# A megakernel of retention and experts: the roots and first scales are queued ahead of the result's store, the third tile's front is moved, and banks are reassigned

## The diff under test

SyncE's function scales(s) is split into store_roots(s) and load_scale(s, j), and these are put elsewhere in its list. Projection, transposition and v of tile 2 go from the start into step 0, with what VectorE, ScalarE and GpSimd do for them. The state updates and outputs of tile 1 use bank1 and bank2 and not banks of h_ps, and the first router's output uses bank0. The pieces in which W1 is centred alternate between y_ps and bank0.

```diff
         def chunk_bank(s, c):
-            return (h_bank[2], h_bank[3])[c] if s == 1 else (bank1[:], bank2[:])[c]
+            return (bank1[:], bank2[:])[c]
+
+        def route_bank(s):
+            return bank0[:] if s == 0 else bank1[:]
...
+        def piece_bank(i):
+            return bank0[:] if i in (2, 4) else y_ps[:]
...
-            def scales(s):
+            def store_roots(s):
                 sp.wait_ge(root_t_ready, s + 1)
...
                 sp.wait_ge(root_stored, DMA * (s + 1))
-                if s == 1:
+
+            def load_scale(s, j):
+                if j == 0 and s == 1:
                     sp.wait_ge(piece_low, PIECES)
                     sp.wait_ge(w2_low, 4)
...
+                elif j == 0 and s >= 2:
+                    sp.wait_ge(act_s_ready, EXPERTS * (s - 1))
+                elif j == 1 and 1 <= s and s + 1 < TILES:
+                    sp.wait_ge(av_done, s + 2)
+                elif j >= 2:
+                    sp.wait_ge(act_s_ready, EXPERTS * s + 2 * j - 3)
...
-            scales(0)
+            store_roots(0)
+            load_scale(0, 0)
+            load_scale(0, 1)
             for f in range(TILES):
-                if f >= 1:
-                    store(f - 1)
+                load_scale(f, 2)
+                load_scale(f, 3)
                 if f + 4 < TILES:
                     load(f + 4)
                     load_transposed(f + 4)
                 if f + 1 < TILES:
-                    scales(f + 1)
+                    store_roots(f + 1)
+                    load_scale(f + 1, 0)
+                    load_scale(f + 1, 1)
+                if f >= 1:
+                    store(f - 1)
...
 # TensorE's list, start
             route(0)
-            project_qk(2)
+            state_updates(1)
             center_piece(2)
-            transpose_k(2)
             center_piece(3)
+            w1_product(0, 0)
             center_piece(4)
+            outputs_within(1, (0, 1))
             transpose_roots(0)
-            w1_product(0, 0)
-            state_updates(1)
-            project_v(2)
-            outputs_within(1, (0, 1, 2, 3))
+            w1_product(0, 1)
+            outputs_within(1, (2, 3))
             outputs_before(1)
-            w1_product(0, 1)
...
 # ScalarE's list, start
-            copy_k(2)
-            mask_q(2)
             high_piece(2)
             high_piece(3)
             high_piece(4)
             copy_roots(0)
-            copy_v(2)
-            high_qk()
             high_second()
             copy_o(1)
-            high_x_t(3)
+            mask_q(2)
+            copy_k(2)
+            high_qk()
...
 # TensorE's slots of a step; the same condition falls away in the lists of VectorE and ScalarE
                 if a < TILES:
-                    if f >= 1 and n == 1:
+                    if n == 1:
                         project_qk(a)
-                    if f >= 1 and n == 3:
+                    if n == 3:
                         transpose_k(a)
-                    if f >= 1 and n == 4:
+                    if n == 4:
                         project_v(a)
...
 # GpSimd's list, start
             root_shares(0)
+            pool.wait_ge(combine_ready, 1)
             low_piece(2)
             low_piece(3)
             low_piece(4)
             root_variance(2, 0)
+            low_second()
             low_qk()
-            low_second()
-            low_x_t(3)
```

More of the change, by code:

```diff
@@ L247, in scales @@
                 sp.wait_ge(root_stored, DMA * (s + 1))
-                if s == 1:
+            def load_scale(s, j):
+                if j == 0 and s == 1:
                     sp.wait_ge(piece_low, PIECES)
                     sp.wait_ge(w2_low, 4)
[L251 to L260, removed]
+                elif j == 0 and s >= 2:
[4 more added lines that the diff above has]
+                    sp.wait_ge(act_s_ready, EXPERTS * s + 2 * j - 3)
+                part = slice(j * row // PARTS, (j + 1) * row // PARTS)
+                sp.dma_start(scale[:, s % 2].rearrange("p e n -> p (e n)")[:, part],
+                             scratch[s % 2, part].partition_broadcast(P)).then_inc(scale_loaded[s % 2][j], DMA)
             def store(s):
@@ L304, in w1_product @@
                     pe.wait_ge(piece_low, 1)
+                    pe.wait_ge(attn_ready, PAIRS + 2)
+                elif u == 1:
                     pe.wait_ge(attn_ready, 2 * PAIRS)
-                elif u == 1:
-                    pe.wait_ge(o_t_ready, 2)
                 else:
@@ L357, in center_piece @@
                     pe.wait_ge(w1_loaded, DMA)
-                    pe.wait_ge(piece_whole, 2)
+                    pe.wait_ge(logits_ready, 1)
                 else:
-                    pe.wait_ge(piece_whole, i)
+                    pe.wait_ge(piece_whole, i - 1)
                 whole = wg_in if i == 0 else w1_in[:, 2 * i - 2:2 * i].rearrange("p e h -> p (e h)")
-                pe.matmul(y_ps[:, 0:whole.shape[1]], cst[:, C_CENTER:C_CENTER + P], whole,
+                pe.matmul(piece_bank(i)[:, 0:whole.shape[1]], cst[:, C_CENTER:C_CENTER + P], whole,
                           start=True, stop=True).then_inc(piece_done, 1)
@@ L371, in project_qk @@
                 else:
-                    pe.wait_ge(o_t_ready, 1 if s == 2 else s)
+                    pe.wait_ge(o_t_ready, s)
+                    pe.wait_ge(root_t_ready, s - 1)
                     if s == 2:
-                        pe.wait_ge(k_d_ready, 1)
-                    else:
-                        pe.wait_ge(root_t_ready, s - 1)
+                        pe.wait_ge(piece_whole, 1 + PIECES)
                 if s < 3:
@@ L444, in state_updates @@
                 elif s == 1:
-                    pe.wait_ge(attn_ready, 2 * PAIRS)
+                    pe.wait_ge(x_hi_ready, 1)
                 else:
@@ L487, in project_out @@
                     pe.wait_ge(second_loaded, DMA)
-                elif s == 1:
-                    pe.wait_ge(logits_ready, 1)
                 pe.wait_ge(o_t_ready, s + 1)
@@ L503, in route @@
                 pe.wait_ge(x_sum_ready, s + 1)
-                pe.wait_ge(x_hi_ready, s + 1)
                 if s == 0:
                     pe.wait_ge(piece_whole, 1)
+                else:
+                    pe.wait_ge(x_hi_ready, s + 1)
                 for g in range(GROUPS):
-                    last = pe.matmul(bank1[:, EXPERTS * g:EXPERTS * (g + 1)], x_sum[:, s % SUM_RING, P * g:P * (g + 1)],
+                    last = pe.matmul(route_bank(s)[:, EXPERTS * g:EXPERTS * (g + 1)], x_sum[:, s % SUM_RING, P * g:P * (g + 1)],
                                      wg_whole[:], start=True, stop=True)
@@ L514, in transpose_roots @@
                 if s == 0:
-                    pe.wait_ge(piece_whole, 1 + PIECES)
+                    pe.wait_ge(piece_whole, PIECES)
                 else:
@@ L685, in shift_logits @@
                 dve.wait_ge(router_done, s + 1)
-                l_ps = bank1[:, 0:GROUPS * EXPERTS].rearrange("p (g e) -> p g e", e=EXPERTS)
+                l_ps = route_bank(s)[:, 0:GROUPS * EXPERTS].rearrange("p (g e) -> p g e", e=EXPERTS)
                 nc.vector.tensor_reduce(top[:], l_ps, AX_X, ALU.max).then_inc(top_ready, 1)
@@ L798, in _ @@
             spread_roots(0)
-            decay_q(2)
-            decay_k(2)
-            statistics(2, 0)
             mask_updates(1)
             scan_states(1)
+            statistics(2, 0)
             for f in range(TILES):
@@ L810, in _ @@
                     statistics(p, 1)
-                if f >= 1 and a < TILES:
+                if a < TILES:
                     decay_q(a)
@@ L866, in high_piece @@
                 hi, whole = (w[:, 2 * i - 2:2 * i].rearrange("p e h -> p (e h)") for w in (w1_hi, w1_in))
-                nc.scalar.copy(hi, y_ps[:])
-                nc.scalar.copy(whole, y_ps[:]).then_inc(piece_whole, 1)
+                nc.scalar.copy(hi, piece_bank(i))
+                nc.scalar.copy(whole, piece_bank(i)).then_inc(piece_whole, 1)
             def high_second():
@@ L997, in _ @@
                 square(u + 5)
-                if 1 <= f and a + 1 < TILES:
+                if a + 1 < TILES:
                     high_x_t(a + 1)
```

## The computation

```python
x = x + retention(layernorm(x) @ Wq, layernorm(x) @ Wk, layernorm(x) @ Wv) @ Wo   # 8 heads, chunks of 64
z = layernorm(x)
top_w, top_i = top_k(softmax(z @ Wg), 2)                  # two of 8 experts
top_w = top_w / (top_w.sum(-1) + 1e-8)
combine = sum(one_hot(top_i) * top_w)                     # tokens x experts
h = square(relu(einsum("td,edh->teh", z, W1)))            # hidden 256
x = x + einsum("te,ted->td", combine, einsum("teh,ehd->ted", h, W2))
```

## Where the time went without the edit

| what | before |
|---|---|
| median of 3 runs (lowest, highest) | 327.1 us (326.84, 328.75) |
| the profiled execution: its time, its span | 328.22 us, 326.4 us |
| TensorE (PE) busy | 289.1 us, 89% |
| VectorE (DVE) busy | 222.1 us, 68% |
| GpSimd (POOL) busy | 205.2 us, 63% |
| ScalarE (ACT) busy | 178.7 us, 55% |
| mean granted TensorE clock | 0.953 |

### Profiler output for the unedited kernel

The page is one execution under the profiler, slowest core; times in us unless marked ns, Lnnn a source line. Parts: engine busy times, 40 slices in busy tenths (PEclk is TensorE's granted clock), DMA queues, the critical chain, the costliest instruction groups (busy, mean ns, idle before and its releaser), DMA issues.

```text
span 326.4 us, 8935 instructions
## 1 busy us (share of the span) xinstructions
PE 289.1 (89%) x3662; PEld 225.1 (69%) x3662; DVE 222.1 (68%) x569; ACT 178.7 (55%) x257; POOL 205.2 (63%) x165
## 2 busy tenths in 40 slices
PE   8996848899999949999699977999799969995995
PEld 5662637678877838778487756877587758873784
DVE  2858517996689355992769808695679738983784
ACT  2445354556756337563583628746484547572872
POOL 3027385977966917769378655679588636570643
PEclk9999768999999977999899997999999997998999
DMA  7354230313110351004410061101520052005201
GB/s 240 103 159 133 65 134 2 132 59 122 50 37 4 100 193 54 14 2 141 154 65 2 20 210 67 66 2 43 188 66 2 4 173 89 33 4 186 104 0 64
DMA packets 13577, 26.80 MB, mean 82 GB/s; under 512 B 1120, under 2 KB 6624, under 8 KB 13536
## 3 DMA queue, kind: packets, MB, share of 16 engines
q1 hardware_dynamic: 13536, 26.23, 24.5%
HBM read 24.00 MB, written 2.23 MB: 80 GB/s over the span
## 4 chain that ended last, share of the span: by engine, by line
PE 48%; issue 18%; POOL 16%; DMA 6%; DVE 5%; ACT 3%; SPq 2%; POOLq 1%; DVEq 0%; ACTq 0%
POOL act_lo L1058 14%; PE h_ps L320 6%; PE y_ps L335 5%; PE y_ps L341 5%; PE h_ps L321 5%; PE h_ps L322 5%; PE y_ps L336 4%; DMA scale<-scratch 4%; DMA scratch<-combine_t 2%; PE bank L468 2%; DVE x_all L678 2%; PE bank L401 2%; PE bank L499 1%; PE bank L508 1%; PE bank L480 1%
## 5 line engine op out<-in xcount | busy, mean ns | idle before, releaser
L1058 POOL TENSOR_TENSOR act_lo<-act_f,act_hi 128x512 fp32r<-128x512 f32 x112 | 145.3, 1319 | 78.9 <-ACT act_f L944 78.6
L752 DVE SCALAR_TENSOR_TENSOR act_s<-h_ps,scale 128x1024 f32<-128x1024 f32 x64 | 77.9, 1218 | 62.3 <-DMA scale<-scratch 47.7
L939 ACT ACTIVATE act_hi<-act_s 128x1024 fp32r<-128x1024 f32 x64 | 67.8, 1060 | 69.4 <-DVE act_s L752 69.2
L944 ACT ACTIVATE act_f<-act_s 128x1024 f32<-128x1024 f32 x64 | 66.8, 1044 | 0.0
L320 PE MATMUL h_ps<-x_hi,w_lo 128*128 128x512 f32 x128 | 56.1, 438 | 6.0 <-DVE act_s L752 4.0
L335 PE MATMUL y_ps<-act_hi,w_lo 128*128 128x512 f32 x128 | 55.9, 436 | 0.0
L321 PE MATMUL h_ps<-x_lo,w_hi 128*128 128x512 f32 x128 | 52.2, 408 | 0.0
L336 PE MATMUL y_ps<-act_hi,w_hi 128*128 128x512 f32 x128 | 52.2, 407 | 0.0
L322 PE MATMUL h_ps<-x_hi,w_hi 128*128 128x512 f32 x128 | 52.1, 407 | 0.0
L341 PE MATMUL y_ps<-act_lo,w_hi 128*128 128x512 f32 x128 | 41.8, 409 | 0.1
L320 PEld LDWEIGHTS h_ps<-x_hi,w_lo 128*128 128x128 f32 x128 | 25.4, 198 | 12.8 <-DVE act_s L752 4.5
(11 more groups left out here) (125 smaller groups left out, 412.0 us busy)
## 6 DMA issues: line engine op xcount, KB each, us to landing
scale<-scratch SPq DMA_DIRECT2D x32, 512.0 KB, 3.8
x_t_in<-x_tr SPq DMA_DIRECT2D x8, 256.0 KB, 4.2
x_all<-x SPq DMA_DIRECT2D x8, 256.0 KB, 4.1
out<-out_sb SPq DMA_DIRECT2D x8, 256.0 KB, 2.0
scale<-w SPq DMA_DIRECT2D x1, 768.0 KB, 5.0
cst<-constants SPq DMA_DIRECT2D x1, 417.0 KB, 5.0
cst<-constants SPq DMA_DIRECT2D x1, 256.0 KB, 2.8
scale<-w SPq DMA_DIRECT2D x1, 256.0 KB, 5.9
```

Source lines behind the costliest of these rows:

```text
L752: nc.vector.scalar_tensor_tensor(out=act_s[:, u % 2], in0=h_ps[:, u % 2], scalar=0.0, in1=scale[:, f % 2, e].unsqueeze(1).to_broadcast([P, ...
L939: nc.scalar.activation(act_hi[:, u % 4], act_s[:, u % 2], ACT.Square).then_inc(act_hi_ready, 1)
L944: nc.scalar.activation(act_f[:, u % 2], act_s[:, u % 2], ACT.Square).then_inc(act_f_ready, 1)
L1058: nc.gpsimd.tensor_tensor(act_lo[:, u % 4, n], act_f[:, u % 2, n], act_hi[:, u % 4, n].bitcast(F32), ALU.subtract).then_inc(pool_low_ready, 1)
```

## On the chip

New time over old: 0.884, so faster.

The kernel with the change took 289.34 us as the median of four runs (288.75 to 291.13), against 327.44 us before (326.84 to 328.75). The ratio is 0.884, with a 95% interval of 0.879 to 0.889: 38.1 us are gone.

A forecast was written before the change was run, and what follows sets the result against it. With the scale waits gone, TensorE alone was to bound steps at about 33 us. From 327.44 us, 29 saved in steps and about 3 at the start, less perhaps 2 given back, gave 297 us, range 287 to 308.

The forecast's parts named there:

- six waits for scales: At tile starts, VectorE's idle wait for first scales, roots queued behind the result's store; ending it saves 29 us.
- First quarter in time: At the boundary shown: roots issued at about 102.4, first quarter lands near 109, before TensorE's first product ends (110.9).
- A step of about 33 us: Steady steps: with the wait gone, TensorE alone sets about 33 us for a step.
- The split between the steps: Saved: 4.4 us in one step, 5.9 in each of three, an estimated 7 together in the last two.
- Given back by tighter order: On VectorE and GpSimd: tighter order gives back perhaps 2 us.
- The step that was mis-sized: the start: Start and first step: third tile's front moved, banks and shared pieces cut waits; about 3 us saved.
- the way to a loss that the prediction named: First step stalls at low clock, q and k ahead of ScalarE's square, quarters late: 332 us; slower chance 0.02.

## Review

### Why the prediction was right, and where it was too small

**The main cause: six waits for scales that stood behind the result's store.** VectorE's first product of a tile needs the tile's scales, the roots of its token weights, which SyncE stores to DRAM and loads back in four quarters. Before, SyncE's list put the roots behind the result's store, which waits for VectorE's last work in the step, and then (in the steps that had them) behind two loads. At the boundary before tile 2's experts the roots lay ready from 102.31 us and were issued at 111.70 (timeline of the kernel before, SyncE's issues alone):

```profile
...
108.67 0.34 SPq L264 DMA_DIRECT2D out<-out_sb  x1
109.05 0.44 SPq L234 DMA_DIRECT2D x_all<-x  x1
109.53 1.98 SPq L239 DMA_DIRECT2D x_t_in<-x_tr  x1
111.70 0.33 SPq L246 DMA_DIRECT2D scratch<-combine_t  x1
...
```

VectorE idled 45.5 us in six such waits (47.7 in seven less 2.24 in the first), and TensorE behind it. The prediction took these waits as the cause, and put their end at 29 us. With SyncE's list alone changed, the kernel took 297.6 us beside 328.5 before, 30.9 us less; with everything but that list changed it took 321.9 us, and VectorE waited 50.6 us for scales in seven waits. So the list is worth about 31 of the 38 us, and 32.6 where it is the last thing added.

**First quarter in time: as forecast.** The prediction had the quarter land before TensorE ended the new tile's first product. In the changed kernel the roots were issued 0.03 us after their copy ended (93.59 to 93.62), and no wait for a quarter is left at any boundary behind the start.

**A step of about 33 us: as forecast.** The prediction took it from one stretch of the kernel before: 32.9 us of solid TensorE work between two tiles' transposes of x, which come once in every step. After, four steps in a row took 32.9 us each (74.21, 107.09, 139.97, 172.85, 205.73). Part of the gain is clock: between 110 and 140 us the granted clock was 0.89 before, in a stretch with the boundary's idle time, and 1.00 after. The row of the kernel before (length; busy us and number of instructions of PE, PEld, DVE, ACT and POOL; granted clock, DMA share, GB/s):

```profile
...
110.00:140.00 30.00, 25.62 (x217) 20.64 (x219) 17.48 (x52) 16.32 (x24) 19.22 (x16) 0.89 0.29 92
...
```

In the step from 120.36 to 159.13 us, at a mean granted clock of 0.93, TensorE was idle for 3.1 us and its work took 35.7 us, not 32.9: of the 5.9 us gained there, 2.8 went with the lower clock.

**The split between the steps: off, the sum not.** The prediction had 22.1 us in the first four stalled steps and, as an estimate, 7 in the last two, which have no loads in the queue. The traces show 19.5 and 11.0. The fourth had less to win (36.1 us before, not 38.8): it has no loads in the queue either. VectorE had waited 9.41, 8.14 and 8.99 us in the three steps with loads, and 6.58, 6.30 and 6.03 in the three without. The last boundary, in the stretch without attention, gave 7.3 us. The two errors went opposite ways, so that their sum came so near, 29 us said and 30.5 measured, is partly luck.

**Given back by tighter order: nothing seen.** The 2 us set aside for a tighter order on VectorE and GpSimd did not appear; TensorE was busy 30.00 of 30 us in both stretches from 80 to 140.

**The step that was mis-sized: the start.** The prediction said about 3 us saved there, for a front moved out, banks and shared pieces. The traces show 10.8 us less up to tile 1's transposes and 2.0 more in the first step: 8.7 net by the unrounded times, 5.7 more than said, which is most of the distance from the predicted 297 to 289.3. The timeline of the start before (start, us, engine, line, operation, count, idle before):

```profile
...
44.78 0.80 PE L480 MATMUL h_ps<-q_d,state 32*32 32x64 f32 x18 [3.37 <-issue]
...
46.31 0.80 PE L320 MATMUL h_ps<-x_hi,w_lo 128*128 128x512 f32 x1 [0.74 <-ACT o_t L910]
...
46.91 0.63 PE L321 MATMUL h_ps<-x_lo,w_hi 128*128 128x512 f32 x1
...
47.33 0.63 PE L322 MATMUL h_ps<-x_hi,w_hi 128*128 128x512 f32 x1
...
52.16 0.66 PE L499 MATMUL bank<-cst,x_all 128*128 128x128 f32 x4 [1.22 <-DVE x_all L678]
...
52.89 0.39 PE L321 MATMUL h_ps<-x_lo,w_hi 128*128 128x512 f32 x1
...
53.12 0.40 PE L322 MATMUL h_ps<-x_hi,w_hi 128*128 128x512 f32 x1
...
```

And after:

```profile
...
27.13 0.79 PE L333 MATMUL h_ps<-x_hi,w_lo 128*128 128x512 f32 x1
...
31.76 0.48 PE L333 MATMUL h_ps<-x_hi,w_lo 128*128 128x512 f32 x1
...
35.41 0.35 PE L492 MATMUL bank<-q_d,state 32*32 32x64 f32 x7 [0.15 <-issue]
...
39.09 1.22 DVE L760 SCALAR_TENSOR_TENSOR act_s<-h_ps,scale 128x1024 f32<-128x1024 f32 x1 [4.28 <-DMA scale<-scratch]
...
41.40 0.66 PE L508 MATMUL bank<-cst,x_all 128*128 128x128 f32 x4 [2.01 <-DVE x_all L686]
...
```

Before, the first tile's second product (46.31) stood behind tile 1's outputs, since these held the banks of h_ps, and behind a stop of 3.37 us in those outputs. After, with the outputs in other banks, both first products were done among the pieces and outputs (27.13 and 31.76), the outputs ended at 35.76 and not 45.58 (3.2 of these 9.8 us are the stop, which shrank to 0.15), and only the first quarter's landing (VectorE at 39.09) then held the transposes. The granted clock (the last but two figure of each row) adds to it. Before:

```profile
...
34.00:40.00 6.00, 5.75 (x178) 4.51 (x181) 2.90 (x9) 1.11 (x6) 2.28 (x2) 0.74 0.18 59
...
40.00:46.00 6.00, 2.21 (x119) 1.74 (x100) 1.23 (x1) 2.76 (x6) 4.29 (x4) 0.83 0.64 209
...
46.00:52.00 6.00, 4.62 (x14) 3.76 (x14) 1.03 (x4) 2.68 (x4) 5.13 (x5) 0.60 0.01 2
...
```

After:

```profile
...
34.00:40.00 6.00, 4.49 (x97) 2.88 (x78) 1.68 (x3) 2.18 (x6) 5.89 (x6) 1.00 0.49 175
...
40.00:46.00 6.00, 3.84 (x27) 3.25 (x27) 5.90 (x17) 3.81 (x7) 4.74 (x5) 1.00 0.28 90
...
46.00:52.00 6.00, 6.00 (x89) 4.76 (x88) 4.71 (x23) 6.00 (x11) 5.23 (x6) 1.00 0.51 164
...
```

It was 0.60 from 46 to 52 us, most of that time at the lower of the clock's two levels (1.2 and 2.4 GHz), after TensorE had stood still for 3.37 us up to 44.78 and again for the copy of the outputs; 128x512 matmuls then started 0.42 us apart (46.91, 47.33), against 0.23 at full clock (52.89, 53.12). After, all three stretches show 1.00. The 0.74 from 34 to 40 us was worth little by itself: with SyncE's list alone changed, which leaves TensorE's list as it was, that stretch ran at 1.00, and the transposes still came at 51.7 us, against 52.2. The Trainium skill, "TensorE: Matmul & The Clock Gate", section "What's actually happening", says that the clock gate sets the rate by how busy TensorE has been, with 1.2 and 2.4 GHz as its levels; the two spacings agree.

Banks and front belong together. With SyncE's list and the third tile's front moved, but the old banks and TensorE's old order, the kernel took 302.3 us, 4.7 more than with the list alone: the way to a loss that the prediction named, q and k ahead of ScalarE's first square, came true there (ScalarE idled 5.90 us for q). In the full change the new banks and TensorE's new order, together, keep it away. Beyond the 3.2 us of the stop, how the 8.7 us divide between banks, TensorE's order and clock was not separated, so the cause of this part stays open; a second bank for the pieces of W1 is somewhere between 0 and 3 us (292.6 without it, intervals that overlap).

### What to carry to other kernels

In a queue that issues in list order, as SyncE's here, an entry can wait for a semaphore of one ahead of it (the roots waited 9.4 us so at the boundary shown): compare when an operand was ready with when its transfer was issued, and put what the next stage needs first ahead of what nobody waits for. Behind an engine that works its list in order one late operand stops more than its reader: here a wait on VectorE idled TensorE by up to 4.4 us, and the granted clock of the stretch around it was 0.89. Moving work out of a stretch gains nothing while something else ends it: here, with the third tile's front gone from the start but the old banks kept, a stop in tile 1's outputs still ended near 45 us, and the next product stood behind it in the same banks.

### What was not expected of the hardware

TensorE stopped in the middle of a run of small matmuls, tile 1's outputs, with no releaser in the profile: for 3.37 us before, and for 3.44 and 3.69 us in two other kernels with tile 1 in the h_ps banks (SyncE's list alone changed, and the third tile's front moved as well), while the first scale quarters (512 KB each) came in. With SyncE's list changed and these quarters issued after the outputs, the stop lasted 1.31 us. In the changed kernel, with another order of TensorE's list, the longest such idle time of its matmuls in the first 70 us was 0.6 us, and 0.15 in these outputs.

The stop came after 46 of the 64 matmuls that end the outputs, but after 63 with the front moved and after 57 in the changed kernel. Counted from the kernel's start it is one place: 725 or 726 matmuls had started before TensorE went on. And each time the profile's view of the DMA queues has one instruction packet of 16 KB close by:

| kernel | matmuls before | stop, us | instruction packet, us | TensorE goes on, us |
|---|---|---|---|---|
| before | 725 | 3.37 | 42.42 to 43.40 | 44.78 |
| SyncE's list alone | 725 | 3.44 | 41.98 to 42.94 | 44.36 |
| SyncE's list and third tile's front | 726 | 3.69 | 42.37 to 43.35 | 44.63 |
| SyncE's list, first quarters later | 725 | 1.31 | 39.13 to 40.09 | 41.30 |
| the whole change | 726 | 0.15 | 33.12 to 34.13 | 35.41 |

TensorE went on 1.2 to 1.4 us after that packet had landed, in all five. In the first three the packet started 1.0 to 1.4 us into the stop, with the quarters under way; with the quarters issued later it started 0.9 us ahead of the stop, and in the whole change 2.1 us ahead.

The Trainium skill, "Runtime: NRT & Kernel Launch", section "Instruction fetch mechanics", says that an engine's instructions are streamed in blocks of 16 KiB by a DMA queue of the sequencer's own, mostly hidden. The 16 KB packets agree with that; of the five kernels it was nearly hidden only in the one with the whole change, at 0.15 us.

A block of instructions that came late behind the large transfers is thus the likely cause of the stop. It is not shown outright: the view doesn't say which engine a packet is for, and no run changed the fetch alone.
